# Layer 2's edges in a graph network: one-hot rows from ScalarE in two passes, gather indices copied for four steps at once

## The edit

The compare that makes `ohT` leaves VectorE. ScalarE makes it as |p - d| and then relu(1 - |p - d|), the second pass in place, after its squares of the same turn. The copy of gather indices is done once for four steps (16 columns), into a ring of eight steps. The loops of GpSimd and VectorE are unrolled eight times instead of four.

```diff
-def gather_stage(kn, e, r, table, width, used):
+def gather_stage(kn, e, r, table, width, used, turns=QUAD):
...
-                                 bass.IndirectOffsetOnAxis(ap=r["idx"][:, st.quad, j:j + 1], axis=0)
+                                 bass.IndirectOffsetOnAxis(ap=r["idx"][:, st.ring if turns == RING else st.quad, j:j + 1], axis=0)
...
         def gpsimd(e, ch):
-            run_steps(e, ch, [(gather_stage(kn, e, r, kn.l2_rows, H, r["v_ok"]), 0)], STEPS, QUAD)
+            run_steps(e, ch, [(gather_stage(kn, e, r, kn.l2_rows, H, r["v_ok"], RING), 0)], STEPS, RING)
...
+            def turned(st):
+                wait_quad(e, r, "ld", st, 1)
+                wait_step(e, r["v_ok"], st, 2)
+                t = r["ohT"][:, st.par, :, :].rearrange("p j c -> p (j c)")
+                ch(e.activation(t, r["lrow"][:, st.quad, :], ACT.Abs, bias=kn.pcol[:, 0:1], scale=-1.0))
+                ch.wait()
+                e.activation(t, t, ACT.Relu, bias=kn.ones[:, 0:1], scale=-1.0).then_inc(r["turned"], 1)
...
-            run_steps(e, ch, [(relu, 5), (square, 3)], STEPS, QUAD)
+            run_steps(e, ch, [(relu, 5), (square, 3), (turned, 1)], STEPS, QUAD)
...
         def vector(e, ch):
-            def turned(st):
-                wait_quad(e, r, "ld", st, 1)
-                wait_step(e, r["v_ok"], st, 2)
-                e.tensor_scalar(r["ohT"][:, st.par, :, :].rearrange("p j c -> p (j c)"), r["lrow"][:, st.quad, :],
-                                kn.pcol[:, 0:1], None, ALU.is_equal).then_inc(r["turned"], 1)
...
+            def idx(steps):
+                at = steps[0].ring
+                e.tensor_copy(r["idx"][:, at:at + 4, :].rearrange("p s j -> p (s j)"),
+                              kn.src_of[:, bass.ds(steps[0].i * G, 4 * G)]).then_inc(r["idx_ok"], 4)
...
-                      + [(scaled, 4), (idx_stage(kn, e, r, kn.src_of), 0), (turned, 1), (shifted, 4)], STEPS, QUAD)
+                      + [(scaled, 4), (idx, 0, 4), (shifted, 4)], STEPS, RING)
...
-                      ("var", [P, 2, G], F32), ("std", [P, 2, G], F32), ("rstd", [P, 2, G], F32), ("idx", [P, 4, G], I32)],
+                      ("var", [P, 2, G], F32), ("std", [P, 2, G], F32), ("rstd", [P, 2, G], F32), ("idx", [P, RING, G], I32)],
```

## What the kernel has to compute

```python
def _L2_gnn_ref(x, edge_index, edge_weights, msg_w, msg_b, msg_g, msg_beta, ...):
    src, dst = (edge_index[0], edge_index[1])
    em = jnp.concatenate([x[src], x[dst]], axis=-1)
    em = jax.nn.relu(layer_norm(em @ msg_w + msg_b, msg_g, msg_beta))
    em = em * edge_weights[:, None]
    msgs = jax.ops.segment_sum(em, dst, num_segments=num_nodes)
```

## Baseline

| what | value |
|---|---|
| time, median of 3 runs | 8701.83 us (8696.72 to 8714.78) |
| the profiled execution's own time | 8663.07 us |
| its span | 8661.2 us |
| PE busy | 5022.5 us (58%) |
| DVE busy | 4626.7 us (53%) |
| POOL busy | 4423.3 us (51%) |
| ACT busy | 2591.9 us (30%) |

### Its profile

The page is one execution under the profiler, slowest core; times in us unless marked ns, Lnnn a source line. Parts: engine busy times, 40 slices in busy tenths (PEclk is TensorE's granted clock), DMA queues, the critical chain, the costliest instruction groups (busy, mean ns, idle before and its releaser), DMA issues. The chain is left out here.

```text
span 8661.2 us, 132070 instructions
## 1 busy us (share of the span) xinstructions
PE 5022.5 (58%) x25390; PEld 3816.4 (44%) x25391; DVE 4626.7 (53%) x15350; ACT 2591.9 (30%) x6676; POOL 4423.3 (51%) x4764
## 2 busy tenths in 40 slices
PE   6666666703444445654545445656666656777776
PEld 4454544502333334643444443344444444555554
DVE  8555555543444444673333335756666665555555
ACT  2333333401222224670000003632223233333333
POOL 0255555536666665555555553066566524555553
PEclk9767666755555556776565656877777766767766
DMA  1233333341111113422222221022222212222222
GB/s 51 69 103 101 106 103 97 108 45 29 48 48 49 48 48 95 119 71 62 59 58 58 58 59 31 13 64 59 58 59 59 58 29 55 54 54 54 54 55 49
DMA packets 858675, 541.08 MB, mean 62 GB/s; under 512 B 652276, under 2 KB 757576, under 8 KB 858184
## 3 DMA queue, kind: packets, MB, share of 16 engines
q0 software_dynamic: 148032, 300.00, 12.8%
q1 hardware_dynamic: 710536, 239.88, 12.8%
HBM read 411.68 MB, written 127.68 MB: 62 GB/s over the span
## 5 line engine op out<-in xcount | busy, mean ns | idle before, releaser
L1333 POOL DMA_INDIRECT l2e_rows<-l_rows,l2e_idx x832 | 839.6, 1009 | 863.2 <-DVE l2e_idx L1341 615.6
L1333 POOL DMA_INDIRECT l3e_rows<-l_rows,l3e_idx x832 | 803.7, 966 | 769.4 <-DVE l3e_idx L1341 486.4
L813 POOL DMA_INDIRECT src_records<-sort_rec,sort_idx x784 | 763.9, 974 | 740.6 <-DVEq L706 480.3
L1333 POOL DMA_INDIRECT l1e_rows<-l_rows,l1e_idx x832 | 789.8, 949 | 664.0 <-DVE l1e_idx L1341 368.0
L1201 POOL DMA_INDIRECT dst_rows<-l0d_out,l0d_idx x832 | 824.5, 991 | 461.8 <-issue 248.3
L866 DVE TENSOR_TENSOR acc<-acc,l1e_pR 128x128 f32 x832 | 238.8, 287 | 881.2 <-DMA l0m_rows<-dst_rows 721.0
L1508 PE MATMUL l1e_pG<-k_weights,l1e_dT 64*128 64x128 f32 x1664 | 237.4, 431 | 699.1 <-ACT l1e_dT L1528 408.7
L2259 PE MATMUL l3e_pH<-l3e_dT,k_weights 50*128 50x256 f32 x832 | 381.3, 549 | 352.6 <-DMA run_ml<-h_nodes 323.4
L1165 PE MATMUL l0d_pT<-identb,l0d_oh 128*128 128x128 bf16 x832 | 125.7, 305 | 689.2 <-DVE l0d_oh L1146 384.7
L1508 PEld LDWEIGHTS l1e_pG<-k_weights,l1e_dT 64*128 64x128 f32 x1664 | 180.0, 297 | 774.2 <-issue 414.0
L1173 PE MATMUL l0d_pX<-table,l0d_ohT 128*128 x1664 | 455.9, 453 | 91.4 <-issue 73.0
(11 more groups left out here) (416 smaller groups left out, 14150.9 us busy)
## 6 DMA issues: line engine op xcount, KB each, us to landing
sort_rows<-lo_rows SPq DMA_DIRECT2D x196, 256.0 KB
sort_rec<-rec SPq DMA_DIRECT2D x98, 472.0 KB
l0m_rows<-dst_rows SPq DMA_DIRECT2D x416, 66.0 KB, 2.1
l0m_rows<-dst_rows POOLq DMA_DIRECT2D x416, 66.0 KB
l1e_rec<-src_records SPq DMA_DIRECT2D x832, 32.0 KB
l2e_lrow<-dst_local SPq DMA_DIRECT2D x208, 128.0 KB
l3e_rec<-src_records SPq DMA_DIRECT2D x832, 25.0 KB
l0d_meta<-src_records SPq DMA_DIRECT2D x832, 6.0 KB
```

The costliest lines, as they stand in the source:

```text
L813: e.indirect_dma_start(kn.by_src_rec[:, :], bass.IndirectOffsetOnAxis(ap=r["idx"][:, st.quad, j:j + 1], axis=0), r["rec"][:, st.quad, j, : ...
L1333: e.indirect_dma_start(r["rows"][:, st.quad, j, 0:width], None, table[:, :], bass.IndirectOffsetOnAxis(ap=r["idx"][:, st.quad, j:j + 1], a ...
```

## On the chip

Slower: a run takes 1.5% more time than it did.

The changed kernel took 8829.31 us (median of 7 runs, 8820.81 to 8849.48) beside 8699.72 us (8 runs) for the kernel before: ratio 1.0149, 95% interval 1.0131 to 1.0167. The profiled execution of it took 8830.9 us of span, 169.7 more than the one before.

The account below looks back on a forecast made before the run. Layer 2's edge steps were taken as paced by a ring of gather, V matmuls, squares, scaling and index copy, no engine being full. Saving 0.6 us in each of 208 steps, about 125 us, gave 8577 us, range 8460 to 8690.

Parts of the forecast that it names:

- A late VectorE turn delays GpSimd only if it is the first of four.: Layer 2's edges: each index copy now releases 16 gathers, so lateness in the other three turns would not delay GpSimd.
- the first copy of each four has no more lead: Layer 2's edges: the first index copy of four comes no earlier than before, a reason not to expect all 308 us.
- Without waits for the index a step was to take 5.2 us: Layer 2's edges: 6.7 us per step minus 1.5 us of index wait, a bound of 308 us gain over 208 steps.
- The gain was taken as 0.6 us per step: Layer 2's edges: expected gain, close to the 0.67 us per step removed from VectorE; about 125 us in all.
- ScalarE isn't the limit: Layer 2's edges: two added passes cost about 1.3 us per step on an engine busy only 2.0 of 6.7 us.
- The strongest way to the other side: One-hot waits behind relu and squares, delaying V matmuls; steps grow some 0.5 us, about 8800 us; slower by over 0.2%: 0.10.

Follow-up runs that it names:

- the copy for two: The changed kernel with the index copy done for two steps at once instead of four: 8904.49 us, ratio 1.0126 (1.0077 to 1.0175).

## Review

### Why the prediction was wrong: the copy for four steps bundled the wait and did not remove it

The forecast was 8577 us, 1.4% faster; the kernel took 8829.31 us, 1.5% slower (ratio 1.0149, 1.0131 to 1.0167).

**The main cause.** One index copy for four steps lets GpSimd issue 16 gathers in one go instead of mostly 12, and all 16 hang on a single VectorE turn. Two numbers show that this is the part that costs. With the copy for four steps alone, the one-hot left on VectorE, the kernel took 9036.09 us, ratio 1.028 (1.0237 to 1.0322), while the longer loops that it needs cost nothing (1.0005, 0.9985 to 1.0025). And the changed kernel, its copy for four steps kept, with one wait added that holds each gather until VectorE has scaled the step four back, took 8701.02 us, ratio 0.9993 (0.9972 to 1.0013). The whole loss hung on when the gathers were let go.

How that becomes time is read from the traces. During such a run VectorE's register instructions rise from about 0.07 us to 0.70 us (slow ones: 7 of 1021 in its first 5 us, 389 of 689 later, none once no gather has run for 2 us), and ScalarE's squares start late. The first step of every four gets its squares on average 9.7 us late, the next copy hangs on that step, and so GpSimd stands 9.3 us before each first gather. Phases of slow queue grew from 553 to 676 us while the stage grew from 1383 to 1517, and fell to 544 with the added wait, at 1380. But with the copy for four steps alone the stage grew by 225 us and these phases by only 104, both against the longer loops alone, and no run changes the slow queue by itself. So it is not shown that it carries the whole loss, and why gathers slow VectorE's queue is open.

**"A late VectorE turn delays GpSimd only if it is the first of four."** So it was, and it was taken for a gain. But all of the delay was moved to that turn: GpSimd waited for the index 26 times in 900 us instead of 49, for 9.4 us (244.3 / 26) instead of 4.1 (198.5 / 49), and in all longer than before. The forecast did say that the first copy of each four has no more lead, and counted that only as a smaller gain; that the lateness of four turns would meet in one had no term in it. This is the step that failed.

**Without waits for the index a step was to take 5.2 us, a gain of up to 308 us.** That the wait was a loss was right, but the change didn't take it away. With every index copied four turns ahead, one copy per step, it fell to 2.4 us in 900, and the kernel was 1.6% faster (8577.66 us, ratio 0.9841, 0.9794 to 0.9887). Even so a step took 6.1 us (1266 / 208), not 5.2. That this other kernel's time is the forecast's 8577 is chance: it was measured beside 8712.05 us for the kernel before. So the idea that the index came too late was right, and the way to give GpSimd more lead was wrong: one copy each turn, earlier, not four at once at the old place.

**The gain was taken as 0.6 us per step, about what VectorE sheds.** VectorE shed less, 0.4 us per step (880 us busy in the stage before, 800 after), and the shedding wasn't worth time. With the one-hot moved alone the kernel took 8818.07 us, ratio 1.0019 (0.999 to 1.0049): nothing gained. Only together with the copy for four steps did it help: 1.028 with that copy alone, 1.0149 with both.

**ScalarE isn't the limit.** Right. The passes took 706 and 722 ns, 1.43 us instead of 1.3, and the V matmuls waited 2.4 us in 900 for the one-hot. The strongest way to the other side was named as this one-hot standing behind relu and squares, about 8800 us. The time came out near that by luck, not by that way, as the kernel with only the one-hot moved shows. The way that did it was not on the list.

**VectorE's idle time before its sums** had no place in the forecast. It was 221.1 us in 900 before 533 sums and became 308.2 before 484. The share of it that the profile calls "issue" went from 138.3 to 279.7, but that share misleads: the kernel with only the longer loops had 226.4 and was no slower.

**The loops of eight** were not priced, and cost nothing: 8796.46 us, ratio 1.0005.

**Granted clock.** It was 0.77 in the window of the middle and is 0.73. TensorE was busy 281 us there and is 238. The V matmuls with the table last 349 ns before and 332 after, those that sum the slots 337 and 343, so a lower clock isn't what made the stage longer.

### What to carry to other kernels

A wait that comes up for one step in four instead of for each isn't a quarter of the wait: ask which lateness will meet in the one step that still waits, and what the pieces let go together will do to the engines behind them. Give a queue of gathers more lead by handing over each piece earlier, at an even pace, rather than several pieces at once: the even early hand-over gave 0.9841 here, the batch 1.028. If a batched hand-over has to stay, one more wait on an engine further down the pipeline can take the loss back (1.0149 to 0.9993).

### What the runs showed of the hardware that was not expected

- Register instructions in VectorE's queue take 0.04 to 0.07 us, and about 0.70 us in phases. These phases hardly ever fell where no gather had run for 2 us (0 of 619 instructions before and 0 of 1174 in the change, 6 of 1359 with the copy alone, 6 of 1032 with the copy for two), hardly in the first 5 us of a run of gathers (11 of 1377, 7 of 1021), and often after (292 of 1274, 389 of 689). VectorE's data instructions keep their duration in them.
- ScalarE's register instructions did not slow (none of 832 in the changed kernel over 0.3 us), yet its squares started up to 14 us after their last visible condition, mostly inside VectorE's slow phases (434 of 497 us). The profile shows no wait for it, and no run here separates the two.
- It comes in another stage too, and not with every stream of gathers. In the kernel before, layer 0's gathers of destination rows (2047 to 3309 us) have 32 runs of 12, and 211 of 2346 register instructions were slow. Layer 1's edges, in runs of 4 and 8, have 32 of 3123, and layer 3's, with the same gather in runs of 4 and 8, 6 of 3129. That looks like the length of the run; but the gather of source records has 48 runs of 8 and 19 of 16, and none of 880 was slow. What else it takes was not tried.
